# Attention output normalised in 32x32 blocks turned by VectorE, with all instruction orders laid out anew

### Which function is being tuned?

```python
# x (64, 128, 512), ctx (64, 128, 256), pos (64, 128, 2); 32 heads of 16
def attention(x, ctx, pos, Wq, Wkv, Wout, bout):
    q = rope(x @ Wq, pos)
    k, v = jnp.split(ctx @ Wkv, 2, axis=-1)
    k = rope(k, pos)
    w = softmax(einsum('bqhd,bkhd->bhqk', q, k) * 16 ** -0.5, axis=-1)
    attn = einsum('bhqk,bkhd->bqhd', w, v).reshape(b, n, 512)
    return attn @ Wout + bout

def ffn(x, gate_up_packed, gate_up_scales, down_packed, down_scales):
    # 4-bit weights, one scale for each 128 inputs and output; INTER = 1408
    gate, up = jnp.split(x @ dequant(gate_up).T, 2, axis=-1)
    y = (silu(gate) * up) @ dequant(down).T
    return y / sqrt(mean(y * y, -1, keepdims=True) + 1e-6)

x = x + attention(layernorm(x), ctx, pos, ...)
x = x + ffn(layernorm(x), ...)
```

### What was edited?

The twelve TensorE transposes of a batch and the copies `av_copy` of ScalarE go. DVE turns each half's bank in 32x32 blocks (`turn_blocks`, one instruction from PSUM to SBUF), takes the reciprocals and multiplies in two parts that also regroup the heads (`divide`), and turns 32x32 blocks again (`turn_back`), which leaves the normalised output with its features on the partitions. `attn_hi` reads it from SBUF instead of PSUM, and `attn_lo` moves from DVE to GpSimd. The rows of Wout are put in the matching order on the host. `misc_b` is now used by `out_project` alone, which takes over the wait on `x1_done`.

```diff
+            def turn_blocks(p, half):                              # DVE
+                H = 2 * p + half
+                dve.wait_ge(sem.av_done, 4 * H + 4)
+                wait(dve, sem.divided, H - 1)
+                dve.transpose(b.blocks[half][:, :], AV[:, :]).then_inc(sem.av_turned, 1)
+
             def divide(p, half):
                 H = 2 * p + half
-                bank = MB[:, :].rearrange("p (h d) -> p h d", d=2 * HD)
-                out = b.attn[:, 256 * half:256 * half + 256].rearrange("p (h d) -> p h d", d=HD)
+                sums = b.blocks[half][:, :].rearrange("p (g d) -> p g d", d=2 * HD)
                 rsum = b.rsum[half][:, :]
-                dve.wait_ge(sem.outT_done, H + 1)
-                dve.reciprocal(rsum, bank[:, :, HD]).then_inc(sem.rsum_done, 1)
+                dve.wait_ge(sem.av_turned, H + 1)
+                dve.reciprocal(rsum, sums[:, :, HD]).then_inc(sem.rsum_done, 1)
                 dve.wait_ge(sem.rsum_done, H + 1)
-                wait(dve, sem.attnT_done, p)
-                dve.tensor_tensor(out, bank[:, :, 0:HD], rsum.unsqueeze(2).broadcast_to([P, HEADS // 2, HD]),
-                                  ALU.mult).then_inc(sem.norm_done, 1)
+                wait(dve, sem.attnT_done, H)
+                for pair in range(2):
+                    values = b.blocks[half][:, 256 * pair:256 * pair + 256].rearrange(
+                        "p (u q d) -> p q u d", u=2, d=2 * HD)[:, :, :, 0:HD]
+                    factors = rsum[:, 8 * pair:8 * pair + 8].rearrange("p (u q) -> p q u", u=2)
+                    last = dve.tensor_tensor(
+                        b.divided[:, 128 * pair:128 * pair + 128].rearrange("p (q u d) -> p q u d", u=2, d=HD),
+                        values, factors.unsqueeze(3).broadcast_to([P, 4, 2, HD]), ALU.mult)
+                last.then_inc(sem.divided, 1)
+
+            def turn_back(p, half):
+                H = 2 * p + half
+                dve.wait_ge(sem.divided, H + 1)
+                wait(dve, sem.alo_done, p)
+                dve.transpose(b.attn[:, 256 * half:256 * half + 256], b.divided[:, :]).then_inc(
+                    sem.attnT_done, 1)
-            def av_copy(t, half):                                  # ACT
-                ...
             def attn_hi(p):
-                act.wait_ge(sem.attnT_done, p + 1)
+                act.wait_ge(sem.attnT_done, 2 * p + 2)
                 wait(act, sem.o_done, p)
-                act.activation(b.aT[0][:, :, :], MB[:, :].rearrange("p (k n) -> p k n", k=KD),
+                act.activation(b.aT[0][:, :, :], b.attn[:, :].rearrange("p (k n) -> p k n", k=KD),
                                ACT.Copy).then_inc(sem.ahi_done, 1)
-            def attn_lo(p):                                        # DVE
-                dve.wait_ge(sem.ahi_done, p + 1)
-                dve.tensor_tensor(b.aT[1][:, :, :], tiled(MB), b.aT[0][:, :, :].bitcast(F32),
-                                  ALU.subtract).then_inc(sem.alo_done, 1)
+            def attn_lo(p):                                        # POOL
+                pool.wait_ge(sem.ahi_done, p + 1)
+                wait(pool, sem.o_done, p)
+                pool.tensor_tensor(b.aT[1][:, :, :], b.attn[:, :].rearrange("p (k n) -> p k n", k=KD),
+                                   b.aT[0][:, :, :].bitcast(F32), ALU.subtract).then_inc(sem.alo_done, 1)
 
             def values(t, u):                                      # PE
                 if u % 4 == 0:
-                    wait(pe, sem.av_copied, 2 * t + u // 4)
+                    wait(pe, sem.av_turned, 2 * t + u // 4)
-            def out_transpose(p, half):
-                ...
-            def attn_transpose(p):
-                ...
             def out_project(p, part=None):
                     pe.wait_ge(sem.alo_done, p + 1)
+                    wait(pe, sem.x1_done, p)
```

```diff
 # DVE
-            join_signs(7)
-            attn_lo(6)
-            spread_nibbles(8)
-            join_signs(8)
-            last_scaled()
-            residual(6)
-            divide(7, 0)
-            f.dve_scale(dve, 0, 0, 1, 2)
-            divide(7, 1)
-            f.gated(dve, 0, 0)
-            attn_lo(7)
-            residual(7)
+            residual(5)
+            spread_nibbles(6)
+            join_signs(6)
+            turn_blocks(7, 0)
+            spread_nibbles(7)
+            divide(7, 0)
+            turn_back(7, 0)
+            join_signs(7)
+            turn_blocks(7, 1)
+            divide(7, 1)
+            turn_back(7, 1)
+            residual(6)
+            f.dve_scale(dve, 0, 0, 1, 2)
+            spread_nibbles(8)
+            join_signs(8)
+            last_scaled()
+            f.gated(dve, 0, 0)
+            residual(7)
 # PE
             f.product(pe, 0, 0, 0, 3)
+            out_project(6, 1)
             f.product(pe, 0, 0, 1, 2)
-            out_transpose(7, 1)
             f.product(pe, 0, 1, 0, 1)
             f.product(pe, 0, 1, 1, 0)
-            attn_transpose(7)
             f.product(pe, 0, 0, 1, 3)
             f.product(pe, 0, 1, 0, 2)
+            f.product(pe, 0, 1, 1, 1)
             out_project(7, 0)
             out_project(7, 1)
-            f.product(pe, 0, 1, 1, 1)
```

More of the change, by code:

```diff
@@ L272, in _ @@
+            load_x(4)
             spread_k_high(0)
@@ L297, in _ @@
             spread_k_low(2)
[L299 to L309, removed]
+            spread_shift(1, 1)
+            load_ctx(5)
+            spread_q_high(3)
+            spread_shift(2, 0)
+            spread_k_high(3)
+            spread_k_low(3)
+            spread_q_low(3)
+            load_piece(3)
+            store_ratios()
+            load_piece(4)
+            spread_shift(2, 1)
+            spread_q_high(4)
+            spread_shift(3, 0)
+            spread_q_low(4)
+            spread_k_high(4)
+            spread_k_low(4)
+            load_ctx(6)
+            spread_shift(3, 1)
+            load_ctx(7)
+            load_x(7)
+            spread_q_high(5)
+            spread_shift(4, 0)
+            spread_k_high(5)
+            spread_q_low(5)
+            spread_k_low(5)
+            spread_shift(4, 1)
+            load_piece(5)
+            spread_q_high(6)
+            spread_k_high(6)
+            spread_k_low(6)
+            spread_q_low(6)
+            spread_shift(5, 0)
             spread_shift(5, 1)
-            store_ratios()
             spread_q_high(7)
             spread_q_low(7)
-            load_piece(7)
             spread_shift(6, 0)
@@ L410, in _ @@
             rope_add_k(1)
+            out_weight_low(0)
+            ctx_lo(2)
+            out_weight_low(1)
+            out_weight_low(2)
+            out_weight_low(3)
+            rope_add_q(2)
+            rstd(3)
+            rope_add_k(2)
             add_bias(0)
             add_bias(1)
-            rstd(3)
-            ctx_lo(2)
-            rope_add_q(2)
-            add_bias(2)
[L417 to L424, removed]
+            ctx_lo(3)
+            rstd(4)
+            rope_add_q(3)
+            attn_lo(0)
+            rope_add_k(3)
+            ctx_lo(4)
+            rope_add_q(4)
+            rstd(5)
+            attn_lo(1)
+            rope_add_k(4)
+            ctx_lo(5)
+            rope_add_q(5)
+            attn_lo(2)
+            rope_add_k(5)
+            rstd(6)
+            add_bias(2)
+            add_bias(3)
+            ctx_lo(6)
+            attn_lo(3)
+            rope_add_q(6)
+            rstd(7)
+            rope_add_k(6)
             ctx_lo(7)
             rope_add_q(7)
+            rope_add_k(7)
+            attn_lo(4)
+            add_bias(4)
+            add_bias(5)
             norm.rstd(pool, 0)
-            rope_add_k(7)
+            attn_lo(5)
+            attn_lo(6)
+            add_bias(6)
             add_bias(7)
+            attn_lo(7)
             f.h_low(pool, 0, 0)
@@ L600, in _ @@
             k_hi(2)
+            x_hi(3)
             exps(0, 3)
[L602 to L620, removed]
+            exps(1, 0)
@@ new lines, in _ @@
+            v_copy(2)
+            ctx_hi(3)
+            row_high(1, 1)
+            gu_copy(2)
+            exps(1, 1)
+            attn_hi(0)
+            gu_copy(3)
+            q_hi(3)
+            exps(1, 2)
+            row_high(2, 0)
+            k_hi(3)
+            exps(1, 3)
+            gu_copy(4)
+            x_hi(4)
+            gu_copy(5)
+            ctx_hi(4)
+            v_copy(3)
+            row_high(2, 1)
+            exps(2, 0)
+            attn_hi(1)
+            exps(2, 1)
@@ new lines, in _ @@
+            q_hi(4)
+            row_high(3, 0)
+            exps(2, 2)
+            exps(2, 3)
+            k_hi(4)
+            x_hi(5)
+            ctx_hi(5)
+            v_copy(4)
+            row_high(3, 1)
+            exps(3, 0)
+            exps(3, 1)
+            attn_hi(2)
+            exps(3, 2)
+            q_hi(5)
+            row_high(4, 0)
+            gu_copy(6)
+            k_hi(5)
+            exps(3, 3)
+            x_hi(6)
+            gu_copy(7)
```

(195 more changed lines are left out.)

455 lines of the change are left out of this document (210 added, 245 removed).

### Where does the old version spend its time?

One profiled execution on the slowest core, in us unless ns is written; L12 is line 12 of the kernel. 1 busy time (PEld: TensorE's weight loads), 2 busy tenths in 40 slices (PEclk: granted clock), 3 DMA queues, 4 the chain that ended last, 5 costly groups with the idle time before them and its releaser, 6 DMA issues.

```text
span 331.3 us, 5887 instructions; the slowest of 8 cores (325.0 to 331.3 us)
## 1 busy us (share of the span) xinstructions
PE 299.5 (90%) x2164; PEld 236.8 (71%) x2164; DVE 242.5 (73%) x411; ACT 202.1 (61%) x334; POOL 88.3 (27%) x104
## 2 busy tenths in 40 slices
PE   0998989999999999999994779999999989999983
PEld 0887757788888888877863556887777858888852
DVE  4656976878888878998861234988998667777784
ACT  5523274446546565534675288786777778787764
POOL 5088471032322322150000022132121153131330
PEclk9999975799999999999999599999999999999998
DMA  5966834425263334335613000000000030000003
GB/s 201 251 196 149 194 81 130 129 84 170 73 178 98 116 113 122 110 94 153 200 43 103 2 0 0 2 1 0 2 0 0 2 128 1 0 3 0 0 0 127
DMA packets 16460, 26.96 MB, mean 81 GB/s; under 512 B 2928, under 2 KB 5040, under 8 KB 16432
## 3 DMA queue, kind: packets, MB, share of 16 engines
q1 hardware_dynamic: 16432, 26.59, 27.6%
HBM read 11.52 MB, written 2.12 MB: 41 GB/s over the span
## 4 chain that ended last, share of the span: by engine, by line
PE 74%; DVE 8%; ACT 5%; issue 4%; DMA 3%; SPq 3%; POOL 2%; POOLq 0%; ACTq 0%; DVEq 0%
PE scores L1677 7%; PE scores L1679 6%; PE misc_b L1040 6%; PE misc_a L1040 6%; PE av_ps L1151 6%; PE turned L1705 5%; PE turned L1134 5%; PE misc_c L1040 5%; PE scores L1112 5%; PE misc_b L1051 3%; PE misc_a L1677 3%; PE misc_a L1679 3%; PE misc_c L1051 2%; PE misc_b L1705 2%; SPq L166 2%
## 5 line engine op out<-in xcount | busy, mean ns | idle before, releaser
L1501 POOL TENSOR_TENSOR h<-gated,h 128x512 fp32r<-128x512 f32 x22 | 28.3, 1287 | 142.5 <-ACT h L1557 142.5
L1534 ACT ACTIVATE scores<-scores,gu_scale_columns 128x512 f32<-128x512 f32 x75 | 49.2, 663 | 19.1 <-PE scores L1679 19.1
L1677 PE MATMUL scores<-zT,w_gu 128*128 128x512 f32 x120 | 48.8, 406 | 4.2 <-DVE scores L1603 2.0
L1679 PE MATMUL scores<-zT,w_gu 128*128 128x512 f32 x120 | 47.2, 393 | 0.0
L809 DVE TENSOR_REDUCE shift<-scores 128x8 f32<-128x1024 f32 x32 | 39.0, 1219 | 8.8 <-PE scores L1112 8.7
L506 ACT ACTIVATE et<-turned 128x1024 f32<-128x1024 f32 x32 | 32.8, 1024 | 17.9 <-PE turned L1134 10.9
L1677 PEld LDWEIGHTS scores<-zT,w_gu 128*128 128x128 f32 x120 | 22.8, 190 | 13.1 <-ACT scores L1534 3.0
L1622 DVE TENSOR_TENSOR turned<-turned,ratio 128x512 f32<-128x512 f32 x40 | 27.6, 693 | 4.9 <-PE turned L1705 4.8
L1534 ACT ACTIVATE misc_a<-misc_a,gu_scale_columns 128x512 f32<-128x512 f32 x35 | 23.2, 662 | 10.3 <-PE misc_a L1679 10.3
L1040 PE MATMUL misc_a<-wkv,cT 128*128 128x512 f32 x96 | 28.9, 441 | 0.3 <-ACT v L497 0.3
L1040 PE MATMUL misc_b<-wo,aT 128*128 128x512 f32 x96 | 25.9, 406 | 0.7 <-DVE aT L773 0.7
(11 more groups left out here) (150 smaller groups left out, 602.8 us busy)
## 6 DMA issues: line engine op xcount, KB each, us to landing
kstack<-kT SPq DMA_DIRECT2D x48, 128.0 KB, 2.9
qstack<-qT SPq DMA_DIRECT2D x48, 128.0 KB, 2.9
ratio<-down_ratios SPq DMA_DIRECT2D x5, 512.0 KB, 5.3
x_all<-in_x SPq DMA_DIRECT2D x8, 256.0 KB, 4.6
out<-x_all SPq DMA_DIRECT2D x8, 256.0 KB, 2.0
packed<-in_L_ffn_gate_up_packed SPq DMA_DIRECT2D x5, 256.0 KB, 3.0
ctx<-in_ctx SPq DMA_DIRECT2D x8, 128.0 KB, 2.8
wkv_raw<-in_L_xattn_Wkv SPq DMA_DIRECT2D x2, 512.0 KB, 7.2
```

The source lines that it names most:

```text
L1501: engine.tensor_tensor(b.h[1][i % RING][:, :], b.gated[i % RING][:, :], b.h[0][i % RING][:, :].bitcast(F32), ALU.subtract).then_inc(sem.hl ...
L1534: act.activation(self.bank(s), self.bank(s), ACT.Copy, scale=self.scale(s, g)).then_inc(self.sem.act_scaled, 1)
L1677: self.nc.tensor.matmul(self.bank(s), w.gu[:, g, column:column + P], zT[1][:, g, :], start=(g == 0), stop=False, skip_group_check=True)
L1679: self.nc.tensor.matmul(self.bank(s), w.gu[:, g, column:column + P], zT[0][:, g, :], start=False, stop=True, skip_group_check=True).then_i ...
```

### What were the times without the change?

| | before |
|---|---|
| median of 3 runs (lowest to highest) | 331.71 us (330.91 to 333.16) |
| the profiled execution's own time | 334.08 us |
| its span on the slowest core | 331.3 us |
| spans of the eight cores | 325.0 to 331.3 us |
| mean granted clock of the eight cores | 0.960 to 0.987 |

### What did the forecast say?

TensorE, busy for all 90.00 us from 75 to 165 us, was taken as the bound; 331.7 less 8 us (middle and ramps) and 4 us (hand-over) gave 319.7, with 319.5 us predicted, between 311 and 328.

### Faster or slower?

The edit saved 2.9% of the run time.

| | before | after |
|---|---|---|
| median of 4 runs (lowest to highest) | 332.43 us (330.91 to 333.16) | 322.62 us (320.73 to 324.69) |
| the profiled execution's own time | 334.08 us | 320.73 us |
| its span on the slowest core | 331.3 us | 318.9 us |

The ratio is 0.971 (95% interval 0.963 to 0.980): the change makes the kernel faster by 9.8 us, 2.9%. The profiled execution of before was slower than its four timed runs and that of the changed kernel was the fastest of its four, so their spans differ by more, 12.4 us.

The account below looks back on a forecast made before the run.

Parts of the forecast that it names:

- the term of 8 us: Middle and ramps: of the 15.7 us of TensorE transposes removed, about 8 us would be gained, as DVE becomes fuller.
- the term of 4 us: Hand-over to the feed-forward: putting the residual ahead of the late packed weights on DVE saves 4 of TensorE's 6.0 us wait.
- TensorE bounds the middle, and loses 15.7 us of work there: From 75 to 165 us TensorE never waits, so all 15.7 us of removed transposes (10.7 avT, 5.0 attn) are on the path.
- DVE becomes the fuller engine, and so shrinks the gain: In the middle DVE needs 17.0 us a batch against TensorE's 15.8, so the saving shrinks towards 0.8 us a batch.
- The price: DVE's added work for turns and split divisions, less the low part: about 1.7 us a batch, 13.5 over eight batches.
- The strongest way to the other side: Longer chains on a full, in-order DVE stall each of eight batches 2 us, giving 334 us; slower by over 1%: 0.06.

### Why was the prediction right in its total and not in all its terms?

**The total.** 319.5 us was forecast, 12.2 below the 331.7 that was known, from two terms: 8 us for the transposes that leave a full TensorE, and 4 us for the hand-over. 322.6 was measured, 9.8 below the before of its own runs, and inside the range of 311 to 328. Its direction and about its size held. Three further kernels take the 9.8 us apart:

- three entries moved on DVE at the hand-over, nothing else changed: 332.9 to 325.1 us;
- the feed-forward's squares and residuals later as well: two runs at 322.1 and 322.7 us, level with the changed kernel;
- from there the turning with its new lists for the middle and the hand-over, in the old start: 316.9 us, 5.5 less;
- and the new start: 322.6 us, 5.7 more.

That the total came near is in part luck: the term of 8 us came out as 5.5 that the new start takes back, the term of 4 us as 7.8, and 2.7 us more came from the feed-forward, which had no term.

The main cause of the outcome is thus order and not the turning. Two changes of order alone, with all twelve transposes of a batch still on TensorE, give the whole measured gain, and the place of the last piece of packed weights on DVE gives 7.8 us of it. The turning put into the lists of before made the kernel slower, 339.8 us (ratio 1.019); with lists of its own the two together are worth 5.5 us, and the new start takes that back. Whether the new lists of the middle would gain with the transposes kept was not tried.

**TensorE bounds the middle, and loses 15.7 us of work there.** The first half was right: before, TensorE was busy for all of 90 us between 75 and 165 us. The 15.7 us, the added busy time of the 24 groups of four transposes, is too much: the next work starts while the last transpose of a group still ends, as here in the kernel before (start us, us).

```profile
103.61 0.60 PE L1051 MATMUL misc_b<-ident,attn 128*128 128x128 f32 x4
104.14 0.67 PE L1134 MATMUL turned<-qstack,kstack 50*128 50x128 f32 x8
```

From the start of a group to the start of what follows it is 0.53 us in the median, 12.2 us for all 24 groups and 10.7 for the 21 of the middle. The middle, from the first product of `scores` to the end of the last `turned`, shrank by 6.3 us, from 144.0 to 137.7, and 5.2 us of that are other work that now stands outside it (3.6 us of projection and products in the hand-over, 1.6 us of dummies at the start). TensorE's idle time in the middle grew from 4.2 to 8.2 us, and its time at the lower clock from about 2.9 to 12.5 us. Half of those 9.6 us, 4.8, is the most that the clock can have cost. 144.0 - 10.7 - 5.2 + 4.0 + 4.8 is 136.9, near the 137.7 measured. The clock's part is the least certain: with only the three entries of the hand-over moved, the middle, whose order is that of before, was at the lower clock for 10 us in its one profile and took 145.1 us. Middle and hand-over together, which hold the same work but for the transposes, the dummies and one product, took 157.2 us with the two order changes alone and 153.7 in the changed kernel: so the turning and its lists gave 3.5 us there, where I had said 8 for the middle and the ramps.

One place in the middle where the clock falls, on core 7 of the changed kernel (in the first lines: stretch, length, busy us of PE, PEld, DVE, ACT, POOL, clock, DMA share, GB/s):

```profile
33.00:40.00 7.00, 5.13 (x34) 3.46 (x32) 5.80 (x9) 1.38 (x3) 4.22 (x5) 0.89 0.74 250
40.00:45.00 5.00, 5.00 (x21) 3.73 (x22) 4.63 (x9) 1.27 (x3) 0.26 (x1) 0.50 0.54 157
```

```profile
36.90 0.66 PE L1302 MATMUL scores<-kstack,qstack 48*128 48x128 f32 x8
38.88 0.38 PE L1310 MATMUL scores<-ident,shift 128*16 128x128 f32 x1 [1.32 <-DVE shift L906]
39.07 1.11 PE L1241 MATMUL misc_a<-ident,kr 128*128 128x128 f32 x4
40.11 1.11 PE L1302 MATMUL scores<-kstack,qstack 48*128 48x128 f32 x8
```

A gap of 1.3 us behind others is followed by eight products in 1.11 us instead of 0.66. The page "TensorE: Matmul & The Clock Gate" of the Trainium skill (HAM oscillation — how this bites in real kernels) tells of a kernel in which a wait for a DMA in every tile throttles TensorE again, so that the next tile starts cold. The trace agrees that work behind idle time runs at the lower clock, with a granted clock of 0.50 over the 5 us behind the gaps, though here the gaps are several short ones. Taking work off an engine that hardly waited opened such gaps, and that term was missing from the sum.

**DVE becomes the fuller engine, and so shrinks the gain.** This is the step that failed. The price was about right: I put it at 13.5 us, and DVE's busy time rose by 15.3, mostly since a turn back takes 0.432 us and not 0.35; the split division adds 0.34 us of busy time a batch, near the 0.3 that I took. But DVE, at 92% of the middle, does not set it: with its maxima taken over half the keys, 13 us less for DVE in the middle, the changed kernel's middle stayed as it was (medians of 137.3 us both, on cores 0 to 3), while the whole took 319.0 us in one run, below the changed kernel's fastest, 320.7, by less than that kernel's own spread of 4 us. What the middle lost shows as many short waits instead, for keys and shifts on their way by DMA, for DVE, ScalarE and GpSimd. TensorE's longest on core 2 of the changed kernel, 30 to 170 us:

```profile
PE scores L1302 <- DMA kstack<-kT: 1.7, 3, 0.8
PE scores L1310 <- DVE shift L906: 1.5, 2, 1.3
PE scores L1302 <- DVE rows L913: 1.4, 2, 0.9
```

Which of these would have to go for the middle to shrink was not tried. Where the lists are not laid out for it, DVE's load does count: with the turning in the old lists, the same relief gave 6.8 us (339.8 to 333.0).

**The hand-over gives 4 us.** The mechanism, a residual that stood on DVE behind a late piece of packed weights, was right, and the term undersized: the stretch from the last `turned` to the last projection shrank by 8.0 us where only DVE's order there was changed, and by 5.6 us in the changed kernel, where it also took over 3.6 us of work from the middle. I counted TensorE's 6.0 us wait and took off a third; left out was that the clock was low for 6.9 us of the hand-over. With the wait gone it was low for none of it, and the same work took 10.4 us instead of 12.9. That is again a cost which follows idleness.

**The feed-forward and the start were in no term.** The feed-forward's stretch shrank by 3.5 us: 2.0 with its squares and residuals moved and the transposes kept, where DVE no longer stands 3.8 us in front of a residual whose factor GpSimd still computes, and 1.5 more in the changed kernel, where one of its products stands ahead of the last projection. The start grew by 3.4 us, and with the old start the kernel is 5.7 us faster; its length accounts for 3.2 of them, and what makes up the rest was not found beyond the cores' spans, which lie closer together. Its signs stood in the diff: 63 dummy transposes moved ahead of the first real work and taken out of the gaps, the sine tables put behind the key weights on ScalarE, which they then have to wait for. I read the start as neutral without following what each step waits for.

**The strongest way to the other side** was a stall of 2 us in each batch that eats the gain and gives 334 us. It did not happen in the changed kernel, but something near it does with the turning in the lists of before: the middle is 11.2 us longer, 1.4 a batch, with TensorE waiting for maxima, shifts and GpSimd's sums and low parts. Less work on DVE took 6.9 of the 11.2 us away; that the rest comes from the order of the lists is likely and was not isolated.

### What carries over to other kernels?

Price a change of method and the new order that comes with it apart: here two moves of order on the old method equal the whole change (322.1 and 322.7 against 322.6 us), and the new method without its own order loses 6.9 us. In an in-order engine look for any entry that waits for a late DMA and ask what stands behind it; three entries moved gave 7.8 us. When TensorE is relieved, count what the removed work really frees (12.2 us here, and not the 15.7 of its groups' busy times), the idle time that opens, and up to half of the time at the low clock behind it. And compare stretches of two kernels only after asking which work moved across the cuts. Dummy work kept the clock up here where it stood in the gaps, and not where it stood ahead of them, in runs that differ in the order of the start's loads as well.

### What did the hardware show that was not expected?

Some of DVE's instructions with all operands in SBUF stretch while GpSimd works through 128x512 elements. In the changed kernel (core 4) the same `magnitude` shift took 1.40 us while GpSimd added the bias, and 0.43 us while it was idle:

```profile
173.94 1.40 DVE L962 TENSOR_SCALAR magnitude<-packed 128x512 uint32<-128x512 uint32 x1
...
178.47 0.43 DVE L962 TENSOR_SCALAR magnitude<-packed 128x512 uint32<-128x512 uint32 x1
```

```profile
173.59 2.91 POOL L394 TENSOR_TENSOR x_all<-x_all,bout 128x512 f32<-128x512 f32 x2
```

The Trainium skill, "Advanced Engine Details and Errata" (VectorE Performance Modes, Mode Summary), says that VectorE's second SBUF port is shared with GpSimd, so that GpSimd's instructions and those of VectorE in a two-port mode block each other; the trace agrees for this pair, 1.40 us against 0.43. The split divisions show it as well: 0.289 us on average with the turning in the old lists, 0.338 in the new ones, and single ones up to 1.34 us, beside the same addition of the bias. Moving the low part to GpSimd isn't free for DVE either: the last scaling of weights, `fw`, took 0.69 us before and 1.56 beside GpSimd's low part in the changed kernel; how much it costs in all was not isolated. The block turns hardly feel it: 0.685 to 0.716 us for 128x512 from PSUM and 0.402 to 0.447 us for 128x256 within SBUF, whether GpSimd works or not, which is about the price of an ordinary pass of that size from PSUM (0.681 and 0.425 us).
